# The pass over adj and its transpose for row and edge sums also multiplies the first random-walk aggregate, in eight open PSUM banks

## The chip, the core and the metric

The kernel runs on one core of one Trainium2 chip. Its time is the device time of one launch in microseconds (us). Each number for a kernel is the median of several runs. The profile is of one execution apart from those runs. The engines are PE (TensorE, the matrix multiply; its weight loads are PEld), DVE (VectorE), ACT (ScalarE), POOL (GpSimd) and SP (SyncE, which here issues nearly all large transfers). `SPq` and `PEq` in a row are the queues of an engine: its transfer issues and its sequencer.

## What is computed

A node matrix x (4096 x 128, float32) passes through eight blocks, four on a graph and four feed-forward. All four graph blocks use the same dense adjacency matrix adj (4096 x 4096, float32, 64 MB). What matters here is the first graph block, and a sum that the second needs:

```python
# block 0, graph; X = layernorm(x), S = adj
R = S + eye(N); R = R / R.sum(-1, keepdims=True)
Xf = Xa = X; Z = 0
for n in range(2):
    A = top_p_attention(Xa, W1, W2, W3)
    Xf = R @ Xf
    Xa = A @ Xa
    Z = Z + Xf @ U1[n].T + Xa @ U2[n].T
```

The kernel needs the row sums of adj for R (`rowsum`), and for block 1 the sum over each row of adj times its transpose, elementwise: `edge[i]` is the sum over j of adj[i, j] * adj[j, i]. It computes R @ Xf as (adj @ Xf + Xf) / (rowsum + 1).

## The kernel before

Everything is float32. adj lies in memory in two layouts, `adj_n` (its rows on partitions) and `adj_t` (transposed). Both are cut as [8 column chunks k][4 quarters q][128 partitions][8 tiles t][512 columns]. So the 32 tiles of 128 rows are numbered q * 8 + i, and one tile over all 4096 columns is 2 MB: 8 pieces of 2 KB on each partition.

The program is a series of stages. A stage has its own buffers and semaphores, its code for each engine, and a barrier of all engines at its end (L42). Nothing of one stage runs beside another.

The stages that the change touches, in the order in which they run:

- `in` loads x and some constants.
- `rs` is `row_sums`. For each of 32 tiles SP loads the tile of adj_n into `a[q]` (L377) and the tile of adj_t into `b[q]` (L379), four slots of each, after the slot's last use (`used[q]`). ACT copies a onto itself and accumulates the row sum into `part` (L388). DVE multiplies b by a (L400), accumulates into `parte`, and copies both sums to `edge` and `rowsum` (L404, L405), which frees the slot. PE has no work.
- `b0load`, then `b0r` (two small DVE operations that make `rinv` from `rowsum`), `b0n` (the layer norm of x into `xa[0]`), `b0c` and `b0d` (copies, the second into `xf`).
- `b0g10` is the first `aggregate`: it reads all of adj_t again (64 MB), 32 loads of 2 MB with 16 KB in a piece (L330, L334), in four slots. For each of 8 column chunks PE multiplies 32 tiles (L346: stationary a node tile of xf, moving 512 columns of adj_t) into one of two PSUM banks; ACT copies the bank to `fT` (L356).
- `b0g20` (`to_nodes`: PE transposes at L247, DVE works on the banks at L1724 and L1725), `b0g30` (`to_channels`: PE L219, ACT L226, DVE L232), `b0u10` (the product with U1), and then `b0g11`, the second aggregate, and the same again.

A float32 matmul stands in the trace as two records, so an aggregate of 256 matmuls has 512 records on PE and 512 on PEld.

Of the kernel before, what the change touches and what calls it, by code (L numbers as in the profile page):

```python
# [101 lines left out]
def flat(ap):  # L102
    return ap.rearrange("p a b -> p (a b)")
# [256 lines left out]
def row_sums(nc, name, adj_n, adj_t, rowsum, edge):  # L360

    with Stage(nc, name) as st:
        a = [st.sb(f"a{q}", [P, NCH, CH]) for q in range(NQ)]
        b = [st.sb(f"b{q}", [P, NCH, CH]) for q in range(NQ)]
        part = st.sb("part", [P, NQ])
        parte = st.sb("parte", [P, NQ])
        loaded = [st.sem(f"loaded{q}") for q in range(NQ)]
        used = [st.sem(f"used{q}") for q in range(NQ)]
        summed = st.sem("summed")
        step = st.sem("step")  # L370
        with nc.Block() as block:
            @block.sync
            def _(sp):
                with sp.Fori(0, JT) as i:
                    for q in range(NQ):
                        sp.wait_ge(used[q], i + 1)
                        sp.dma_start(a[q][:, :, :], adj_n[:, q, :, bass.ds(i, 1), :]  # L377
                                     .rearrange("k p o c -> p (k o) c")).then_inc(loaded[q], 16)
                        sp.dma_start(b[q][:, :, :], adj_t[:, q, :, bass.ds(i, 1), :]  # L379
                                     .rearrange("k p o c -> p (k o) c")).then_inc(loaded[q], 16)  # L380

            @block.scalar
            def _(act):
                with act.Fori(0, JT) as i:
                    for q in range(NQ):
                        act.wait_ge(loaded[q], i * 32 + 32)
                        act.wait_ge(used[q], i + 1)
                        act.activation(flat(a[q][:, :, :]), flat(a[q][:, :, :]), ACT.Copy,  # L388
                                       accum_out=part[:, q:q + 1]).then_inc(summed, 1)

            @block.vector
            def _(dve):
                for q in range(NQ):
                    dve.sem_inc(used[q], 1)
                chain = Chain(dve, step)
                with dve.Fori(0, JT) as i:
                    chain.loop(i, NQ)
                    for q in range(NQ):
                        dve.wait_ge(summed, i * NQ + q + 1)
                        chain.step(dve.scalar_tensor_tensor(  # L400
                            flat(b[q][:, :, :]), flat(a[q][:, :, :]), 1.0, flat(b[q][:, :, :]),
                            ALU.mult, ALU.mult, accum_out=parte[:, q:q + 1]))
                        at = i + q * JT
                        dve.tensor_copy(edge[:, bass.ds(at, 1)], parte[:, q:q + 1])  # L404
                        dve.tensor_copy(rowsum[:, bass.ds(at, 1)], part[:, q:q + 1]).then_inc(used[q], 1)  # L405
                chain.end(JT)
# [1289 lines left out]
def block0(nc, d, x, ident, ones_row):  # L1696
    with Stage(nc, "b0") as st:
# [8 lines left out]
        vector_steps(nc, "b0r", lambda dve, chain: (  # L1706
            chain.step(dve.tensor_scalar(rinv[:, :], d["rowsum"][:, :], 1.0, None, ALU.add)),
            chain.step(dve.reciprocal(rinv[:, :], rinv[:, :]))))
# [3 lines left out]
        with Stage(nc, "b0f") as s2:  # L1712
            fT = s2.sb("fT", [P, N])
# [4 lines left out]
                dve.tensor_copy(xf[:, :, :], xa[0][:, :, :])))  # L1718
            for n in range(2):
                aggregate(nc, f"b0g1{n}", d["adj_t"], xf, fT)  # L1720
# [274 lines left out]
def adj_ffn_network(nc, d, out, first=0, last=8):  # L1995
    with Stage(nc, "net") as st:
# [9 lines left out]
        if first <= 2:  # L2006
            row_sums(nc, "rs", d["adj_n"], d["adj_t"], rowsum, edge)
# [102 lines left out]
```

## Time and profile before

| | us |
|---|---|
| median of 3 runs | 9530.75 |
| lowest, highest | 9519.87, 9544.86 |
| profiled execution, its own time | 9552.74 |
| its span | 9551.0 |

| engine | busy us | share of the span |
|---|---|---|
| PE | 6370.4 | 67% |
| DVE | 5023.7 | 53% |
| ACT | 2046.6 | 21% |
| POOL | 91.5 | 1% |

The profiled execution lies 22 us over the median. The shares are means over stages of very different kinds: in the first 410 us PE has no work, and the stage is one of transfers, ACT and DVE. What a change in one stage is worth has to be read there.

### The profile page before, as it was taken

The numbers are of one execution on the slowest core, as the hardware profiler recorded it, in microseconds if no ns is written. First come the engines' busy times: TensorE is split into PE (matmuls) and PEld (weight loads), VectorE is DVE, ScalarE is ACT, GpSimd is POOL, SyncE is SP. The second block draws the span as 40 slices with busy tenths as digits, with TensorE's granted clock in tenths as the row PEclk, the third lists the DMA queues.
The fourth block names the chain that finished last, engine by engine and source line by source line (L and its number), as shares of the span: only waits on it lengthen the run. The fifth ranks groups of instructions, "written<-read, shape, count | busy, mean of one in ns | idle before, by whom it ended". The sixth has DMA issues, their size and how long they took to land. (4 is left out here: it accounts for less than half of the span.)

```text
span 9551.0 us, 73248 instructions
## 1 busy us (share of the span) xinstructions
PE 6370.4 (67%) x20922; PEld 3087.6 (32%) x20922; DVE 5023.7 (53%) x12020; ACT 2046.6 (21%) x2367; POOL 91.5 (1%) x150
## 2 busy tenths in 40 slices
PE   0099666666555555510495699799763986989988
PEld 0044344444333333310342122333321333534443
DVE  3400577777588888878407911444128887140022
ACT  2200233332222222200000055222022332100023
POOL 0000000000000000000000000000000000000000
PEclk9999666666666666655696799899875777889979
DMA  9767000000000000000250000000600000007600
GB/s 336 276 242 281 1 1 1 1 1 1 1 1 1 1 1 1 1 0 0 79 213 20 0 1 1 19 0 0 250 34 0 0 0 10 0 41 271 260 0 9
DMA packets 103275, 562.23 MB, mean 59 GB/s; under 512 B 7465, under 2 KB 9275, under 8 KB 77116
## 3 DMA queue, kind: packets, MB, share of 16 engines
q1 hardware_dynamic: 100580, 552.48, 15.6%
q10 hardware_dynamic: 2280, 5.74, 0.2%
q14 instruction: 341, 2.79, 0.1%
q8 instruction: 74, 1.21, 0.1%
HBM read 556.10 MB, written 2.10 MB: 58 GB/s over the span
## 5 line engine op out<-in xcount | busy, mean ns | idle before, releaser
L597 PE MATMUL b0a_lg<-b0q_kT,b0a_q 64*128 64x512 f32 x1024 | 917.0, 1074 | 454.4 <-ACT b0a_logit L649 449.4
L346 PE MATMUL b0g_bank<-b0g_slot,b0f_xf 128*128 128x512 f32 x1024 | 448.6, 599 | 478.6 <-DMA b0g_slot<-in_adj_t 472.3
L597 PEld LDWEIGHTS b0a_lg<-b0q_kT,b0a_q 64*128 64x128 f32 x1024 | 319.1, 326 | 962.6 <-ACT b0a_logit L649 543.8
L624 PE MATMUL b0a_acc<-b_xa,b0a_probT 128*128 128x128 f32 x4096 | 606.1, 299 | 0.0
L690 DVE MAX8 b0a_cand<-b0a_logit 128x8 f32<-128x64 f32 (+1 forms) x3072 | 582.8, 238 | 36.4 <-ACT b0a_logit L649 28.9
L436 DVE SCALAR_TENSOR_TENSOR b0a_cscr<-b0a_cexp,b0a_small 128x512 f32<-128x512 f32 (+1 forms) x832 | 515.8, 620 | 145.5 <-ACT b0a_logit L649 129.2
L624 PEld LDWEIGHTS b0a_acc<-b_xa,b0a_probT 128*128 128x128 f32 x4096 | 559.7, 212 | 15.3 <-ACT b0a_probT L663 15.3
L605 PE MATMUL b0a_acc<-b0a_ones,b0a_count 128*1 128x1 f32 x128 | 12.1, 164 | 722.0 <-DVEq L749 722.0
L649 ACT ACTIVATE b0a_logit<-b0a_lg 128x1024 f32<-128x1024 f32 x256 | 255.6, 1023 | 869.8 <-DVEq L778 505.9
L346 PEld LDWEIGHTS b0g_bank<-b0g_slot,b0f_xf 128*128 128x128 f32 x1024 | 195.1, 192 | 730.6 <-DMA b0g_slot<-in_adj_t 472.5
L612 PE MATMUL b0a_tr<-net_ident,b0a_prob 128*128 128x128 f32 x2048 | 373.1, 322 | 70.8 <-DVEq L777 49.9
L663 ACT ACTIVATE b0a_probT<-b0a_tr 128x512 f32<-128x512 f32 x512 | 305.9, 597 | 480.0 <-PE b0a_tr L612 480.0
L1545 PE MATMUL g2s_y_ps<-g2s_hc,net_ident 128*128 128x512 f32 x512 | 365.4, 865 | 62.5 <-DVE g2s_hc L1616 62.5
L612 PEld LDWEIGHTS b0a_tr<-net_ident,b0a_prob 128*128 128x128 f32 x2048 | 298.0, 169 | 165.4 <-issue 115.1
L1172 DVE TENSOR_TENSOR f1w_act_out<-f1w_act_out,f1w_gt 128x512 f32<-128x512 f32 (+1 forms) x192 | 131.8, 686 | 368.6 <-ACT f1w_act_out L1154 368.6
L1611 DVE TENSOR_TENSOR_SCAN g2s_h<-g2s_dA,g2s_state,g2s_dbu 128x1024 f32<-128x1024 f32 x128 | 306.8, 2397 | 4.5
L768 DVE MATCH_REPLACE8 b0a_logit<-b0a_keep,b0a_prob 128x1024 f32<-128x1024 f32 x256 | 306.6, 1209 | 0.0
L1255 PE MATMUL f1e_sc<-f1b_kr,f1b_qr 32*128 32x512 f32 (+3 forms) x1152 | 221.1, 858 | 109.8 <-DVE f1e_part L1266 83.9
L1400 ACT ACTIVATE f1k_pT<-f1k_sc 128x2048 f32<-128x2048 f32 (+2 forms) x144 | 249.8, 1735 | 203.2 <-PE f1k_sc L1367 203.2
L774 DVE SCALAR_TENSOR_TENSOR b0a_prob<-b0a_logit,b0a_small,b0a_prob 128x4096 f32<-128x4096 f32 x64 | 287.0, 4485 | 2.3
L400 DVE SCALAR_TENSOR_TENSOR rs_b<-rs_a,rs_b 128x4096 f32<-128x4096 f32 x32 | 141.6, 4425 | 256.1 <-ACT rs_a L388 256.1
L1724 DVE TENSOR_TENSOR b0f_xf<-b0g_bank,b0f_xf 128x512 f32<-128x512 f32 x16 | 11.1, 692 | 478.3 <-PE b0g_bank L247 477.8
(607 smaller groups left out, 10013.4 us busy)
## 6 DMA issues: line engine op xcount, KB each, us to landing
b0g_slot<-in_adj_t SPq DMA_DIRECT2D x64, 2048.0 KB, 8.5
rs_a<-in_adj_n SPq DMA_DIRECT2D x32, 2048.0 KB, 19.5
rs_b<-in_adj_t SPq DMA_DIRECT2D x32, 2048.0 KB, 21.1
g1a_slot<-in_adj_t SPq DMA_DIRECT2D x32, 2048.0 KB, 8.5
g2g_slot<-in_adj_t SPq DMA_DIRECT2D x32, 2048.0 KB, 8.4
g3a_slot<-in_adj_n SPq DMA_DIRECT2D x32, 2048.0 KB, 8.4
g3c_slot<-in_adj_t SPq DMA_DIRECT2D x32, 2048.0 KB, 8.6
net_x<-in_x SPq DMA_DIRECT2D x2, 2048.0 KB
```

What stands on the lines that cost most here:

```text
L346: last = pe.matmul(bank[b][:, :], a[:, q * JT + t, :], slot[q][:, t, :], start=q == 0 and t == 0, stop=q == NQ - 1 and t == JT - 1)
L436: chain.step(dve.scalar_tensor_tensor(scratch, value, r["TRIAL"], value, ALU.is_gt, ALU.mult, accum_out=r["MASS"]), aside)
L597: last = pe.matmul(lg[:, c // 2 % 2, c % 2 * CH:(c % 2 + 1) * CH], q[s][:, :], kT[:, c * CH:(c + 1) * CH], start=True, stop=True)
L612: last = pe.transpose(tr[g % 2][:, j * P:(j + 1) * P], prob[s][:, at:at + P], ident)
L624: last = pe.matmul(acc[s], probT[:, n * P:(n + 1) * P], xa[:, n, :], start=n == 0, stop=n == NT - 1)
L649: act.activation(logit[s][:, h * 1024:(h + 1) * 1024], lg[:, h % 2, :], ACT.Copy).then_inc(lg_taken, 1)
L663: act.activation(probT[:, g * CH:(g + 1) * CH], tr[g % 2][:, :], ACT.Copy).then_inc(turned_taken, 1)
L690: yield dve.max(cand[s][:, c, :], logit[s][:, c * chunk:(c + 1) * chunk])
L768: last = dve.match_replace(out=g[:, seg], in_to_replace=keep[:, n, :], in_values=k[:, seg], imm_value=MARK)
L774: chain.step(dve.scalar_tensor_tensor(k, g, r["EDGE"], k, ALU.is_gt, ALU.mult, accum_out=r["KEPT"]))
L1545: last = pe.matmul(y_ps[d][:, c * CH:(c + 1) * CH], ident, hc[m % 2][:, c * CH:(c + 1) * CH], start=n == 0, stop=n == S - 1)
L1611: dve.tensor_tensor_scan(h[m % 2][:, :], dA[m % 2][:, :], dbu[:, :], state[:, m:m + 1], ALU.mult, ALU.add).then_inc(h_ready, 1)
```

## The change

`row_sums` becomes `row_sums_and_first`, and moves. It is now called in block 0 behind `b0d`, where `xf` is ready, and `b0r` stands behind it. The call of `aggregate` for n = 0 is gone.

In the new stage the loads and their four slots are as before. PE takes each tile b[q] too: for each of the 8 column chunks c it multiplies `b[q][:, c, :]` by the node tile of xf into `bank[c]`. So all eight banks stay open over all 32 tiles. Behind the last tile ACT copies the four even banks into `fT`, and DVE the four odd ones. The sums are accumulated straight into `rowsum` and `edge`. The product of DVE goes over a, not over b, which PE reads. Slot a[q] is free when DVE is done (`multiplied`), slot b[q] when PE is done (`weighed`). All loops are unrolled. `fT` now shares memory with `xa[1]`, which is not in use yet.

```diff
-def row_sums(nc, name, adj_n, adj_t, rowsum, edge):
+def row_sums_and_first(nc, name, adj_n, adj_t, x, outT, rowsum, edge):
...
+        bank = [st.ps(f"bank{c}", [P, CH]) for c in range(NCH)]
...
+        tiles = [(i, q, q * JT + i) for i in range(JT) for q in range(NQ)]
...
             def _(sp):
-                with sp.Fori(0, JT) as i:
-                    for q in range(NQ):
-                        sp.wait_ge(used[q], i + 1)
-                        sp.dma_start(a[q][:, :, :], adj_n[:, q, :, bass.ds(i, 1), :]
...
+                for i, q, t in tiles:
+                    if i:
+                        sp.wait_ge(multiplied[q], i)
+                    sp.dma_start(a[q][:, :, :], adj_n[:, q, :, i:i + 1, :]
+                                 .rearrange("k p o c -> p (k o) c")).then_inc(loaded[q], 16)
+                    if i:
+                        sp.wait_ge(weighed[q], i)
+                    sp.dma_start(b[q][:, :, :], adj_t[:, q, :, i:i + 1, :]
+                                 .rearrange("k p o c -> p (k o) c")).then_inc(loaded[q], 16)
+
+            @block.tensor
+            def _(pe):
+                for n, (i, q, t) in enumerate(tiles):
+                    pe.wait_ge(loaded[q], 32 * (i + 1))
+                    for c in range(NCH):
+                        last = pe.matmul(bank[c][:, :], x[:, t, :], b[q][:, c, :], start=n == 0, stop=n == NT - 1)
+                    last.then_inc(weighed[q], 1)
+                pe.drain().then_inc(neighbours, 1)
...
+                for i, q, t in tiles:
+                    act.wait_ge(loaded[q], 32 * (i + 1))
+                    act.activation(flat(a[q][:, :, :]), flat(a[q][:, :, :]), ACT.Copy,
+                                   accum_out=rowsum[:, t:t + 1]).then_inc(summed, 1)
+                act.wait_ge(neighbours, 1)
+                for c in range(0, NCH, 2):
+                    act.activation(outT[:, c * CH:(c + 1) * CH], bank[c][:, :], ACT.Copy)
...
+                for n, (i, q, t) in enumerate(tiles):
+                    dve.wait_ge(summed, n + 1)
+                    dve.scalar_tensor_tensor(flat(a[q][:, :, :]), flat(a[q][:, :, :]), 1.0, flat(b[q][:, :, :]),
+                                             ALU.mult, ALU.mult, accum_out=edge[:, t:t + 1]).then_inc(multiplied[q], 1)
+                dve.wait_ge(neighbours, 1)
+                for c in range(1, NCH, 2):
+                    dve.tensor_copy(outT[:, c * CH:(c + 1) * CH], bank[c][:, :])
...
             for n in range(2):
-                aggregate(nc, f"b0g1{n}", d["adj_t"], xf, fT)
+                if n:
+                    aggregate(nc, f"b0g1{n}", d["adj_t"], xf, fT)
```

On PE, at the place of the first aggregate (rs_bank are the eight banks, b0g_bank those of the old stage), the difference of the two programs is:

```order
-L344 ISA
-L346 MATMUL b0g_bank<-b0g_slot,b0f_xf 128x512 x32
-L344 REGISTER_ALU
-L346 MATMUL b0g_bank<-b0g_slot,b0f_xf 128x512 x32
-L340 REGISTER_ALU
-L340 COMPARE_AND_BRANCH
-L326 UNCONDITIONAL_BRANCH
+L386 UNCONDITIONAL_BRANCH
+L391 MATMUL rs_bank<-rs_b,b0f_xf 128x512 x256
+L373 UNCONDITIONAL_BRANCH
```

A loop of four turns over two banks, 32 matmuls to a bank in one turn, has become one straight row of 256 matmuls on the tiles of the new stage.

On DVE, behind the copy into `xf`, the new stage and `b0r` now stand ahead of the first `to_nodes` (b_xa is `fT` now, b_rinv is `rinv`):

```order
+L405 UNCONDITIONAL_BRANCH
+L409 SCALAR_TENSOR_TENSOR rs_a,net_edge<-rs_a,rs_b 128x4096 x32
+L413 COPY b_xa<-rs_bank 128x512 x4
+L373 UNCONDITIONAL_BRANCH
+L1698 UNCONDITIONAL_BRANCH
+L1725 TENSOR_SCALAR b_rinv<-net_rowsum 128x32
+L1726 RECIPROCAL b_rinv<-b_rinv 128x32
+L1697 UNCONDITIONAL_BRANCH
```

The 64 small copies of the sums are gone, and four copies out of PSUM have come at the stage's end.

## Rows read from the trace of the kernel before

**Rows 1.** The page, transfer issues: count, KB each, median us from issue to landing.

```profile
b0g_slot<-in_adj_t SPq DMA_DIRECT2D x64, 2048.0 KB, 8.5
rs_a<-in_adj_n SPq DMA_DIRECT2D x32, 2048.0 KB, 19.5
rs_b<-in_adj_t SPq DMA_DIRECT2D x32, 2048.0 KB, 21.1
```

**Rows 2.** Stretches: length, busy PE, PEld, DVE, ACT, POOL; granted clock, DMA share, GB/s.

```profile
722.00:729.00 7.00, 0.00 (x0) 0.00 (x0) 0.00 (x0) 0.00 (x0) 0.00 (x0) 0.64 0.94 358
731.00:738.00 7.00, 7.00 (x14) 3.06 (x13) 0.00 (x0) 0.00 (x0) 0.00 (x0) 0.77 1.02 435
...
500.00:680.00 180.00, 177.09 (x410) 77.22 (x409) 0.00 (x0) 3.58 (x6) 0.00 (x0) 1.00 0.74 280
30.00:200.00 170.00, 0.00 (x0) 0.00 (x0) 65.75 (x56) 57.06 (x32) 0.00 (x0) 1.00 1.02 347
200.00:390.00 190.00, 0.00 (x0) 0.00 (x0) 75.13 (x64) 64.47 (x36) 0.00 (x0) 1.00 1.02 354
```

**Rows 3.** Timeline of stage rs: start us, duration us, instruction, [idle before].

```profile
12.48 0.41 SPq L377 DMA_DIRECT2D rs_a<-in_adj_n  x1
...
30.34 1.28 ACT L388 ACT_TABLE_LOAD   x1 [30.34 <-DMA rs_b<-in_adj_t]
...
189.44 0.15 DVE L405 COPY net_rowsum<-rs_part 128x1 f32 x1
...
197.88 6.85 SPq L377 DMA_DIRECT2D rs_a<-in_adj_n  x1
...
402.15 3.62 ACT L388 ACTIVATE rs_a<-rs_a 128x4096 f32<-128x4096 f32 x1 [6.80 <-DMA rs_b<-in_adj_t]
...
405.89 4.43 DVE L400 SCALAR_TENSOR_TENSOR rs_b<-rs_a,rs_b 128x4096 f32<-128x4096 f32 x1 [5.68 <-ACT rs_a L388]
...
410.57 0.15 DVE L405 COPY net_rowsum<-rs_part 128x1 f32 x1
411.46 0.83 SPq L121 DMA_DIRECT2D b_w<-in_L_W  x2
```

**Rows 4.** Timeline of the first aggregate, the next stage, and the second aggregate's start.

```profile
453.83 2.42 SPq L330 DMA_DIRECT2D b0g_slot<-in_adj_t  x4
462.17 30.61 PE L346 MATMUL b0g_bank<-b0g_slot,b0f_xf 128*128 128x512 f32 x64 [462.17 <-DMA b0g_slot<-in_adj_t]
...
493.04 27.73 PE L346 MATMUL b0g_bank<-b0g_slot,b0f_xf 128*128 128x512 f32 x64 [0.25 <-issue]
...
691.60 3.68 PE L247 MATMUL b0g_bank<-net_ident,b0f_fT 128*128 128x128 f32 x32 [1.54 <-PEq L42]
...
730.07 29.79 PE L346 MATMUL b0g_bank<-b0g_slot,b0f_xf 128*128 128x512 f32 x64 [10.11 <-DMA b0g_slot<-in_adj_t]
```

**Rows 5.** The queue waits of SP from 440 to 730 us: total, times, longest.

```profile
SPq L334 <- PE b0g_bank L346: 189.0, 28, 15.8
```

**Rows 6.** Timeline of the weight loads of that aggregate, at its start and later.

```profile
463.19 0.34 PEld L346 LDWEIGHTS b0g_bank<-b0g_slot,b0f_xf 128*128 128x128 f32 x1 [0.52 <-issue]
...
489.19 0.19 PEld L346 LDWEIGHTS b0g_bank<-b0g_slot,b0f_xf 128*128 128x128 f32 x1 [0.24 <-issue]
```

**Rows 7.** Stretches behind the end of PE's work at 695.3 us (columns as in Rows 2).

```profile
697.00:700.00 3.00, 0.00 (x0) 0.00 (x0) 2.86 (x5) 0.00 (x0) 0.00 (x0) 1.00 0.00 0
700.00:702.00 2.00, 0.00 (x0) 0.00 (x0) 1.90 (x4) 0.00 (x0) 0.00 (x0) 0.53 0.00 0
...
734.00:736.00 2.00, 2.00 (x5) 0.76 (x4) 0.00 (x0) 0.00 (x0) 0.00 (x0) 0.94 0.94 401
```

**Rows 8.** Timeline of the stages behind the aggregate: transposes and copies out of PSUM.

```profile
692.26 0.69 DVE L1724 TENSOR_TENSOR b0f_xf<-b0g_bank,b0f_xf 128x512 f32<-128x512 f32 x1 [239.30 <-PE b0g_bank L247]
...
704.76 6.41 PE L219 MATMUL b0g_bank<-net_ident,b0f_xf 128*128 128x128 f32 x32 [9.48 <-PEq L42]
705.88 0.60 ACT L226 ACTIVATE b0f_fT<-b0g_bank 128x512 f32<-128x512 f32 x1 [15.06 <-PE b0g_bank L219]
706.73 0.69 DVE L232 COPY b0f_fT<-b0g_bank 128x512 f32<-128x512 f32 x1 [2.90 <-PE b0g_bank L219]
```

More of the change, by code:

```diff
@@ L364, in row_sums @@
         b = [st.sb(f"b{q}", [P, NCH, CH]) for q in range(NQ)]
-        part = st.sb("part", [P, NQ])
-        parte = st.sb("parte", [P, NQ])
+        bank = [st.ps(f"bank{c}", [P, CH]) for c in range(NCH)]
         loaded = [st.sem(f"loaded{q}") for q in range(NQ)]
-        used = [st.sem(f"used{q}") for q in range(NQ)]
+        multiplied = [st.sem(f"multiplied{q}") for q in range(NQ)]
+        weighed = [st.sem(f"weighed{q}") for q in range(NQ)]
         summed = st.sem("summed")
-        step = st.sem("step")
+        neighbours = st.sem("neighbours")
+        tiles = [(i, q, q * JT + i) for i in range(JT) for q in range(NQ)]
         with nc.Block() as block:
@@ L373, in _ @@
             def _(sp):
-                with sp.Fori(0, JT) as i:
-                    for q in range(NQ):
-                        sp.wait_ge(used[q], i + 1)
-                        sp.dma_start(a[q][:, :, :], adj_n[:, q, :, bass.ds(i, 1), :]
-                                     .rearrange("k p o c -> p (k o) c")).then_inc(loaded[q], 16)
-                        sp.dma_start(b[q][:, :, :], adj_t[:, q, :, bass.ds(i, 1), :]
-                                     .rearrange("k p o c -> p (k o) c")).then_inc(loaded[q], 16)
+                for i, q, t in tiles:
[7 more added lines that the diff above has]
+                                 .rearrange("k p o c -> p (k o) c")).then_inc(loaded[q], 16)
@@ L382, in _ @@
+            @block.tensor
[6 more added lines that the diff above has]
+                pe.drain().then_inc(neighbours, 1)
             @block.scalar
             def _(act):
[L384 to L389, printed above, removed]
+                for i, q, t in tiles:
[5 more added lines that the diff above has]
+                    act.activation(outT[:, c * CH:(c + 1) * CH], bank[c][:, :], ACT.Copy)
@@ L391, in _ @@
             @block.vector
             def _(dve):
[L393 to L405, printed above, removed]
@@ L406, in _ @@
-                chain.end(JT)
+                for n, (i, q, t) in enumerate(tiles):
[5 more added lines that the diff above has]
+                    dve.tensor_copy(outT[:, c * CH:(c + 1) * CH], bank[c][:, :])
@@ L1704, in block0 @@
                             (w2[:, :], d["L0_W2"]), (w3[:, :], d["L0_W3"])])
-        vector_steps(nc, "b0r", lambda dve, chain: (
-            chain.step(dve.tensor_scalar(rinv[:, :], d["rowsum"][:, :], 1.0, None, ALU.add)),
-            chain.step(dve.reciprocal(rinv[:, :], rinv[:, :]))))
         norm(nc, "b0n", x, xa[0], None, ident, 1e-5)
@@ L1712, in block0 @@
         with Stage(nc, "b0f") as s2:
-            fT = s2.sb("fT", [P, N])
+            fT = flat(xa[1][:, :, :])
             xf = s2.sb("xf", [P, NT, C])
@@ L1718, in block0 @@
                 dve.tensor_copy(xf[:, :, :], xa[0][:, :, :])))
+            row_sums_and_first(nc, "rs", d["adj_n"], d["adj_t"], xf, fT, d["rowsum"], d["edge"])
+            vector_steps(nc, "b0r", lambda dve, chain: (
+                chain.step(dve.tensor_scalar(rinv[:, :], d["rowsum"][:, :], 1.0, None, ALU.add)),
+                chain.step(dve.reciprocal(rinv[:, :], rinv[:, :]))))
             for n in range(2):
-                aggregate(nc, f"b0g1{n}", d["adj_t"], xf, fT)
+                if n:
+                    aggregate(nc, f"b0g1{n}", d["adj_t"], xf, fT)
                 def normed(dve, chain, k, bank):
@@ L2005, in adj_ffn_network @@
         load(nc, "in", [(flat(x[:, :, :]), d["x"]), (sel[:, :], d["sel"])])
-        if first <= 2:
-            row_sums(nc, "rs", d["adj_n"], d["adj_t"], rowsum, edge)
         stages = [lambda: block0(nc, d, x, ident_, ones_row),
```

## The prediction, made before the changed kernel ran

> **What bounds the kernel now.** Stages follow each other with barriers between them, so each of the two stages concerned is read for itself.
>
> Stage rs first, by stretches. From 30 to 390 us the share of the DMA engines is 1.02, at 347 and 354 GB/s, while DVE is busy about 40% and ACT a third of the time, and PE not at all [rows 2]. No engine is busy even half the time: the loads are the bound. The timeline agrees. The first tile has landed at 30.34 us and the last at 402.15 us [rows 3], so a tile of 4 MB comes every (402.15 - 30.34) / 31 = 12.0 us. The slots are not what holds the loads back: DVE frees the slot of tile 12 at 189.6 us, and SP issues the next load into it at 197.88 us [rows 3], 8 us later. A load lands 19.5 to 21.1 us after its issue, against 8.5 us in the aggregate [rows 1]; several loads are queued.
>
> The aggregate second. There the granted clock is at 2.4 GHz (1.00), PE is busy for 177.09 of 180 us, and the DMA share is only 0.74 [rows 2]. SP waits for PE 28 times, 189.0 us in all [rows 5]. This stage is bound by PE, and its 64 MB of loads fit beside it. So one stage has full loads and an idle PE, and the other a full PE and spare loads.
>
> **What is removed.** The first aggregate, from SP's first issue at 453.83 us to the first transpose of the next stage at 691.60 us [rows 4]: 237.8 us. That contains 8.3 us of waiting for the first load, the 256 matmuls, and one barrier. Nothing else runs beside it, so all of it leaves the path. The 64 copies of sums in rs and the table loads of ACT go as well, but they lie under the loads and give nothing.
>
> **What is added on PE, tile by tile.** 32 matmuls (64 records) take 27.73 us at 2.4 GHz [rows 4], so the 8 matmuls of a tile take 6.93 us. At 1.2 GHz a weight load follows every 0.52 + 0.34 = 0.86 us instead of every 0.43 us [rows 6]; with 16 records in a tile that is 13.8 us. A tile comes every 12.0 us. At the high clock PE works 6.93 us and then waits 5.1 us.
>
> Does the clock hold through such gaps? PE ended a short job at 691.60 + 3.68 = 695.3 us [rows 4]. The granted clock was still 1.00 to 700 us and then near 0.50 [rows 7], some 5 us after the end. So a gap of 5.1 us is about long enough to lose it. The way back: the second aggregate began low at 730.07 us and was at 0.94 between 734 and 736 us [rows 4, 7]; its first 64 records took 29.79 us, those of the first aggregate 30.61, where 27.73 is the time at the high clock: 2.1 and 2.9 us lost in the ramp [rows 4]. So a burst that starts low is 2.1 to 2.9 us longer, 9.0 to 9.8 us, and the gap behind it shrinks to some 2 to 3 us, in which the clock held behind 695.3 us. Either way PE ends its tile before the next has landed. I take a mixture of the two, 6.93 to 9.8 us, and 8 us for the last tile. All of it lies beside the loads.
>
> [...]
>
> **Do the loads stay as they are?** The same 64 transfers of 2 MB in the same pieces go through the same queue of SP. What is new there is one wait more per tile: behind `multiplied` the load of b waits for `weighed`, and everything later in SP's queue waits with it. But b's slot was last used by a tile whose successors are three tiles of loads away. DVE ends its product 3.62 + 0.19 + 4.43 us after the landing, about 8.2 us [rows 3], and 8 us were still left to the reissue. PE, with 6.93 to 9.8 us, is ready at nearly the same moment, and b is issued behind a, some 6 us later. The wait is covered by 8 us or more. If PE needed 13.8 us for a tile, the cover would shrink with each tile and be used up. As for PE's reads beside the loads, the nearest rows show a DMA rate of 435 GB/s with PE at work and 358 GB/s just before, without it [rows 2]. The second contains the start of the loads, so this shows no gain, only that no loss is seen. I put the loads at 0, with +1% (4 us) for noise.
>
> **The end of the stage.** Let the last tile land at L (402.15 us before). Before, DVE's last copy ended at 410.72 us, L + 8.6, and the next stage began 0.7 us later [rows 3]. Now PE ends at L + 6.9 to 9.8, and DVE its product at L + 8.2. Then DVE copies four banks, 0.69 us each [rows 8] and some 0.03 between them, 2.9 us, and ACT four at 0.60 us [rows 8] beside it. That ends at L + 11.1 (PE at the high clock) to L + 12.9 (a low start). So the stage is 2.5 to 4.3 us longer; I take 3.4.
>
> **Behind it.** `b0r` is only moved. In `b0g20` PE came out of the aggregate at the high clock, and DVE had its first bank 0.66 us after the first transpose; where PE starts low, ACT has its bank after 1.12 us [rows 4, 8]. Now PE has been idle for some 5 us ahead of it and may start low: +0.5 us. The rest of the stage is paced by DVE.
>
> **The sum.** -237.8 + 3.4 + 0.5 = -233.9 us. The profiled span of 9551.0 us becomes 9317 us. That execution took 9552.74 us, 22 us over the median of 9530.75, and nothing in these stages explains the difference, so the step is taken from the median: 9530.75 - 233.9 = 9297 us.
>
> **Rival A, PE becomes the bound of the pass.** If the clock stays low through all bursts, PE needs 32 * 13.8 = 442 us from the first landing, 17.9 us after the first issue. With 3.1 us for drain and copies the stage ends 463 us after its first issue, against 398.2 us before (410.72 - 12.48). That is +65: -237.8 + 65 + 0.5 = -172, or 9358 us. For it: the gap of 5.1 us. Against it: a PE at 13.8 us a tile would have no gaps at all, and without gaps the clock was high within 4 to 6 us in both aggregates [rows 4, 7]. The state undoes itself.
>
> **Rival B, the loads slow down.** All code of the stage is now straight, so PE's 1024 records (matmuls and weight loads), SP's issues and the rest must be fetched while 4 slots of loads are queued, and PE reads the slots while they fill. A single late fetch would cost about the landing time of a queued load, 20 us [rows 1]. PE has slack of 5 us a tile for it; SP has the loads already queued. If one or two come through, or if the loads run 5 to 10% slower over 390 us, the time is 20 to 39 us longer: 9327 us for the middle. Against it: at 280 GB/s beside a busy PE nothing is seen [rows 2].
>
> **Rival C, slower than before.** Each matmul now goes to another bank, where 32 in a row went to the same one. If changing the bank with the group left open stalled PE, PE would bound the pass. The point from which this decides: 17.9 + 32 T + 3.6 = 398.2 + 237.8 gives T = 19.2 us a tile, 2.4 us a matmul, where the high clock gives 0.87 and the low one 1.72. With a stall of 1 us a matmul at the low clock T is 21.8 us, the stage is 320 us longer, and the time 9613 us. The nearest row is the 0.25 us of idle time at a change of bank in the aggregate [rows 4], which contains a drain and a wait. At 0.25 us a matmul and the high clock T is 8.9 us, still hidden.
>
> **Rival D, the gain isn't there.** The second reading could stay in the program. The order of instructions excludes it: the 256 matmuls stand in the new stage, and the first aggregate is gone.
>
> **Chances.** The forecast 0.87, A 0.04, B 0.08, C 0.01, D nothing. The forecast's own range is -240 to -215 us off the median, with the runs' own spread of about 12 us to either side: 9272 to 9320 us. To leave out no more than two in ten it could end there; for the unknown price of B I let it reach 9335 us. A change of 0.3% is 29 us, about what can be told from none here. Faster by more than that: 0.98; within it: 0.01; slower: 0.01.
>
> **What would show it.** In the profile after, the new stage has a DMA share near 1.0 at about 350 GB/s, from its first issue near 53 us to about 455 us, with PE busy for 220 to 310 us of it. ACT waits for the load of b in every tile, every 12.0 us. The first aggregate's 237.8 us are missing, and the second is unchanged at 27.73 us for 64 records. Right on the clock: bursts of 6.9 to 9.8 us. Wrong: bursts of 13.8 us without gaps (A); more than 12.3 us between landings, or SP waiting for PE (B, C).

## The result and the profile after

| | before | after |
|---|---|---|
| median, us | 9527.3 | 9373.77 |
| lowest, highest | 9519.87, 9544.86 | 9364.02, 9386.03 |
| span of the profiled execution | 9551.0 | 9380.5 |

The changed kernel takes 0.9831 of the time of the kernel before, with a 95% interval from 0.9817 to 0.9845. That is 153.5 us faster by the medians and 170.5 us by the two profiled spans. The forecast was 9297 us and its range ended at 9335 us. So the direction was right, and the size was wrong by 77 us.

**The new stage did what was forecast.** First its stretches, with the columns of [rows 2]:

```profile
70.00:240.00 170.00, 121.42 (x222) 49.80 (x223) 62.07 (x28) 51.82 (x28) 0.00 (x0) 0.86 1.01 346
240.00:430.00 190.00, 135.84 (x259) 55.09 (x257) 70.94 (x32) 59.35 (x32) 0.00 (x0) 0.86 1.02 356
```

The transfers are as busy as in the stage before (1.02 at 347 and 354 GB/s there), and PE now works 71% of that time beside them. The timeline shows its bursts, one for each tile, the first and last among them (start, duration, idle time before):

```profile
52.55 0.38 SPq L379 DMA_DIRECT2D rs_a<-in_adj_n  x1
...
69.91 8.63 PE L391 MATMUL rs_bank<-rs_b,b0f_xf 128*128 128x512 f32 x16 [69.91 <-DMA rs_b<-in_adj_t]
...
135.14 10.15 PE L391 MATMUL rs_bank<-rs_b,b0f_xf 128*128 128x512 f32 x16 [3.07 <-DMA rs_b<-in_adj_t]
...
170.67 7.13 PE L391 MATMUL rs_bank<-rs_b,b0f_xf 128*128 128x512 f32 x16 [1.44 <-DMA rs_b<-in_adj_t]
...
443.73 9.45 PE L391 MATMUL rs_bank<-rs_b,b0f_xf 128*128 128x512 f32 x16 [4.97 <-DMA rs_b<-in_adj_t]
...
453.27 2.48 DVE L413 COPY b_xa<-rs_bank 128x512 f32<-128x512 f32 x4 [1.38 <-PEq L393]
...
458.03 5.66 PE L247 MATMUL b0g_bank<-net_ident,b_xa 128*128 128x128 f32 x32 [4.85 <-PEq L42]
...
495.72 2.07 PE L346 MATMUL b0g_bank<-b0g_slot,b0f_xf 128*128 128x512 f32 x2 [9.60 <-DMA b0g_slot<-in_adj_t]
```

`b_xa` and `b0f_fT` share memory, so the output of the stage carries the first name here. Every gap of PE ends with a load of b. A tile comes every (443.73 - 69.91) / 31 = 12.06 us, where it was 12.0. The transposes that followed the first aggregate begin at 458.03 us in place of 691.60 [rows 4], 233.6 us earlier. The second aggregate begins at 495.72 us in place of 730.07, 234.4 us earlier. The sum in the prediction, for the profile, was 233.9.

**The rest was given back where no line was changed.** Three places of the timeline, before and then after: the first product of the first attention stage, the transposes behind that stage, and the stage behind the second one.

```profile
1026.91 2.10 PE L597 MATMUL b0a_lg<-b0q_kT,b0a_q 64*128 64x512 f32 x3 [1.96 <-POOL b0a_q L588]
...
2412.28 5.99 PE L219 MATMUL b0g_bank<-net_ident,b_xa 128*128 128x128 f32 x32 [4.59 <-PEq L42]
...
4125.31 2.00 PE L929 MATMUL b0wr_bank<-b0q_kT,b0w_qb 64*128 64x512 f32 x4 [1.05 <-PEq L42]
```

```profile
792.44 1.38 PE L604 MATMUL b0a_lg<-b0q_kT,b0a_q 64*128 64x512 f32 x2 [1.96 <-POOL b0a_q L595]
...
2209.25 5.35 PE L219 MATMUL b0g_bank<-net_ident,b_xa 128*128 128x128 f32 x32 [4.56 <-PEq L42]
...
3955.48 1.52 PE L936 MATMUL b0wr_bank<-b0q_kT,b0w_qb 64*128 64x512 f32 x3 [1.05 <-PEq L42]
```

The lead is 234.5 us at the first place, 203.0 at the second, 169.8 at the third, and 170.5 at the end. So each of the two attention stages became some 32 us longer.

The waits in the first attention stage tell where. Before (1027 to 2405 us) and after (792 to 2203 us), with columns: total us, times, longest:

```profile
ACT b0a_logit L649 <- DVEq L778: 248.1, 30, 9.6
...
PE b0a_lg L597 <- ACT b0a_logit L649: 206.1, 30, 8.2
...
DVE b0a_logit L768 <- issue: 80.3, 32, 3.8
```

```profile
ACT b0a_logit L656 <- DVEq L785: 284.9, 30, 9.8
...
PE b0a_lg L604 <- ACT b0a_logit L656: 243.0, 30, 8.4
...
DVE b0a_logit L775 <- issue: 117.1, 33, 4.0
```

PE waits 37 us more for ACT, ACT waits 37 us more for DVE, and DVE is idle 37 us more ahead of L775, where it waits for nothing that the profile shows ("issue"). Over both stages the view of that line has, before and after:

```profile
  issue: 160.2, 64
```

```profile
  issue: 232.5, 65
```

That is 72 us more. The stages became 31.4 + 33.2 = 64.6 us longer.

What stands ahead of L775? It is the first work in the second arm of an If. For each tile of 128 rows DVE compares a count with a limit: with too many failed rows it would search whole rows (the first arm, some 200 instructions), otherwise it goes on with the candidates (the second arm). With these inputs it takes the second arm each time, so it jumps over the first. The loop holds two copies of this code, A and B, one for each buffer, and the tables below give the mean jump in each. Two turns before, one behind the other, and then one after:

```profile
1381.21 0.09 DVE L768 MATCH_VALUE_LOAD b0a_logit<-b0a_keep,b0a_prob 128x8 f32 x1 [1.42 <-issue]
```

```profile
1424.35 0.09 DVE L768 MATCH_VALUE_LOAD b0a_logit<-b0a_keep,b0a_prob 128x8 f32 x1 [3.71 <-issue]
```

```profile
1200.47 0.09 DVE L775 MATCH_VALUE_LOAD b0a_logit<-b0a_keep,b0a_prob 128x8 f32 x1 [3.78 <-issue]
```

Before, the turns alternate all through the loop between 1.4 and 3.7 us: one copy is cheap, the other dear. After, both copies are dear in both stages. In the trace's records the jump alone, from the start of the branch to the start of the next instruction, takes 0.54 us in a cheap turn and 2.8 to 2.9 on average in a dear one. 31 turns more at 2.3 us are 71 us.

The change didn't touch this code, but it moved it. Ahead of it DVE now has 28 instructions more (29 in the compiled program), since its loops in the new stage are unrolled.

### The profile page after: what moved, and what is told of

The parts are those of the page before. It is cut to its first block and busy times, and to the rows that moved or that the text cites. A ratio compares the mean times of both kernels' runs of the same rounds, so it can differ in the third digit from the quotient of the medians.

```text
span 9380.5 us, 72696 instructions
## 1 busy us (share of the span) xinstructions
PE 6431.7 (69%) x20922; PEld 3108.5 (33%) x20922; DVE 5015.9 (53%) x11960; ACT 2032.9 (22%) x2355; POOL 93.4 (1%) x150
## 3 DMA queue, kind: packets, MB, share of 16 engines
q8 instruction: 77, 1.26, 0.1%
## 5 line engine op out<-in xcount | busy, mean ns | idle before, releaser
L443 DVE SCALAR_TENSOR_TENSOR b0a_cscr<-b0a_cexp,b0a_small 128x512 f32<-128x512 f32 (+1 forms) x832 | 515.1, 619 | 153.5 <-ACT b0a_logit L656 137.5
L391 PE MATMUL rs_bank<-rs_b,b0f_xf 128*128 128x512 f32 x512 | 273.9, 696 | 179.2 <-DMA rs_b<-in_adj_t 179.2
L775 DVE MATCH_REPLACE8 b0a_logit<-b0a_keep,b0a_prob 128x1024 f32<-128x1024 f32 x256 | 306.6, 1209 | 2.3 <-issue 2.3
L409 DVE SCALAR_TENSOR_TENSOR rs_a<-rs_a,rs_b 128x4096 f32<-128x4096 f32 x32 | 141.6, 4426 | 258.8 <-ACT rs_a L399 258.8
L1389 PE MATMUL f1k_acc<-f1k_pT,f1b_v 128*64 128x512 f32 (+3 forms) x1152 | 260.0, 572 | 0.4 <-POOL f1k_pT L1416 0.4
```

The lines of the kernel that those rows point to most:

```text
L391: last = pe.matmul(bank[c][:, :], x[:, t, :], b[q][:, c, :], start=n == 0, stop=n == NT - 1)
L443: chain.step(dve.scalar_tensor_tensor(scratch, value, r["TRIAL"], value, ALU.is_gt, ALU.mult, accum_out=r["MASS"]), aside)
L775: last = dve.match_replace(out=g[:, seg], in_to_replace=keep[:, n, :], in_values=k[:, seg], imm_value=MARK)
L1389: last = pe.matmul(acc[g % 2][odd][at:at + 64, lo:CH], v[:, hd // 2, b, (1 - odd) * HD:(1 - odd) * HD + 64], pT[u % 2][:, hd, lo:CH], star ...
```

## The experiments

My theory was that **the place of DVE's code** decides what the jump costs. The rival, for the first four kernels, was that something else in the new stage slows what follows. The edit is a number of one-column memsets into a scratch buffer that nothing reads. They stand ahead of DVE's first tile in `rs`, where it waits for that tile's loads, in both kernels (the expectation of the kernel before with 93 says "behind its loop"; the edit has them ahead of it). The tables count the DVE instructions that stand ahead of the attention code beyond those of the kernel before. Each ratio is to the kernel before measured beside that kernel, and its median was between 9527.3 and 9552.6 us from one set of runs to the next. So a difference of two medians from different sets is uncertain by 10 to 25 us.

**The kernel before, moved by the same 28 instructions.**

```diff
+        idle = st.sb("idle", [P, 28])
...
                 chain = Chain(dve, step)
+                for n in range(28):
+                    dve.memset(idle[:, n:n + 1], 0.0)
                 with dve.Fori(0, JT) as i:
```

> The kernel before with 28 one-column memsets of DVE into a scratch tile of their own, in stage rs, where DVE waits some 18 us for the first load anyway. They cost nothing there; what they change is that all later code of DVE stands 28 instructions further on, which is where the fused kernel has it. Theory 1, the place of DVE's code: in the two attention stages the idle time of DVE behind the jump over the unused branch (160 us in 64 jumps before, 232 us after) rises to about 230 us, and the time to about 9527 + 66 = 9593 us. Theory 2, the attention stages are slower in the fused kernel by its data, its semaphores or the state in which PE is left: 9527 us, unchanged, and 160 us.

Measured: 9628.48 us, 1.0087 [1.0068, 1.0106] of before, 92 us slower than the 9536.4 beside it. The profiled span is 73.5 us longer (9624.5 against 9551.0). The line's idle time:

```profile
  issue: 231.2, 65
```

28 memsets, 0.83 us of work inside a wait, cost 92 us, and the idle time is that of the changed kernel. The new stage isn't needed for the loss. The idle time makes up 71 of the 92 us, or of the 73.5 between the profiles.

**The changed kernel, moved by 100, 228 and 56 more.** Here with 100:

```diff
+                for n in range(100):
+                    dve.memset(idle[:, n:n + 1], 0.0)
                 for n, (i, q, t) in enumerate(tiles):
```

A packet of the page's queue `q14` held 8192 bytes (2.79 MB in 341 before). The 64 bytes an instruction are an estimate from the queue `q8`: 3 packets of 16.4 KB more after, for 768 records more of PE. Both are shown behind the table.

> The fused kernel with 100 one-column memsets of DVE into a scratch tile, in the wait for the first load of the fused stage, so that DVE's later code stands 128 instructions further on than in the kernel before, one fetch of 8192 bytes at the 64 bytes an instruction that the packets suggest. Theory 1, if the place counts modulo such a fetch: the idle time behind the jumps falls from 232 to about 160 us and the time to about 9374 - 66 = 9308 us. Theory 1 with another period: some other time between 9230 (all jumps short) and 9374. Theory 2: 9374 us, unchanged, and 232 us.

> The same with 228 memsets: 256 instructions further on than in the kernel before. Theory 1: the idle time behind the jumps is about 160 us and the time about 9308 us, whether the period is 128 or 256 instructions; if it is 256, this run does it and the one with 100 does not. Theory 2: 9374 us, unchanged.

> The same with 56 memsets, so that DVE's later code stands 84 instructions further on than before, a place that neither kernel has tried. Theory 1: a long jump idles some 2.25 us more than a short one, and there are 32 of each of the two copies in the loop in all, so the time is one of 9374 (both long), about 9302 to 9308 (one copy short in each stage) and about 9230 us (both short), or between where the two stages differ. Theory 2: 9374 us.

| kernel | more than before | median us | ratio [95%] | idle ahead of the line, us | jump in copies A, B of stage 1; A, B of stage 2, us |
|---|---|---|---|---|---|
| before | 0 | 9527.3 | | 160.2 | 0.55, 2.85; 2.87, 0.54 |
| after | 28 | 9373.77 | 0.9831 [0.9817, 0.9845] | 232.5 | 2.91, 2.79; 2.82, 2.81 |
| before + 28 | 28 | 9628.48 | 1.0087 [1.0068, 1.0106] | 231.2 | 2.82, 2.86; 2.82, 2.84 |
| after + 56 | 84 | 9303.27 | 0.9750 [0.9733, 0.9766] | 156.4 | 2.24, 0.54; 0.53, 2.89 |
| after + 100 | 128 | 9285.08 | 0.9729 [0.9703, 0.9754] | 158.7 | 0.54, 2.84; 2.79, 0.54 |
| after + 228 | 256 | 9291.45 | 0.9739 [0.9722, 0.9756] | 159.0 | 0.54, 2.85; 2.79, 0.54 |

At 0, 128 and 256 the same copies are cheap; at 84 the other ones; at 28 none. More instructions made the changed kernel 70 to 89 us faster by the medians, 91 to 101 us by the profiled spans. The pattern comes back after 128 instructions, which fits code that is fetched in blocks of 128, or of a number that divides it. The page's queue of instruction fetches moves about 8 KB in a packet, before and after (columns: packets, MB, share):

```profile
q14 instruction: 341, 2.79, 0.1%
```

```profile
q14 instruction: 328, 2.69, 0.1%
```

That is 2.79 MB / 341 = 8.2 KB, and each full packet of the trace has 8192 bytes. How many instructions are in it? The new stage has straight code of PE, and the views give PE's records and the packets of both instruction queues for the same 370 us of it:

```profile
70.00:440.00 370.00, 264.40 (x496) 107.85 (x496) 137.44 (x62) 114.88 (x62) 0.00 (x0) 0.86 1.01 349
```

```profile
q8 instruction: 4, 0.07, 0.1%
q14 instruction: 2, 0.02, 0.0%
```

In the first 450 us of before, where PE has no work, `q8` has no packet and `q14` has 2. So I take `q8` for PE's. Over the whole page it has, before and after:

```profile
q8 instruction: 74, 1.21, 0.1%
```

```profile
q8 instruction: 77, 1.26, 0.1%
```

A packet of it holds 1.26 MB / 77 = 16.4 KB. In the stage 4 of them came for 992 records of PE, 66 bytes for each. In the whole program 3 more came, 49 KB, where the change has 192 matmuls of four records more in its code, 768: 64 bytes for each. If an instruction of DVE is as long as one of PE, which no run shows by itself, a packet of 8192 bytes is 128 instructions, and that is the distance after which the pattern comes back.

A dear jump contains a fetch. From 1421.0 to 1424.4 us of before, in the turn of 3.71 us above, `q14` has

```profile
q14 instruction: 1, 0.01, 0.9%
```

and from 1379.6 to 1381.3 us, in the turn of 1.42 us, it has none. The trace's records give the same for every turn of before: in each of the 30 jumps over 2 us one such packet begins, 0.99 to 1.28 us behind the branch's start, and in none of the 34 under 0.7 us. After, all 61 jumps over 2 us have one, or two. The number of packets over the whole page doesn't follow the loss: it is lower after. What counts is whether DVE has to wait for one.

**The same 28 behind the attention stages**, in `b0wr`, where DVE waits for PE. And **the kernel before, unchanged, once more.**

```diff
+                    for n in range(28):
+                        dve.memset(idle[:, n:n + 1], 0.0)
                     dve.wait_ge(acc_ready, 1)
```

> The changed kernel with 28 further one-column memsets on DVE, placed behind both attention stages (in the stage b0wr, where DVE waits 12.5 us for PE). Theory 1 (only the place of the attention stages' own code counts, so what follows them can't matter to them): DVE's idle time ahead of L775 stays at 232 us, 65 times, the attention stages keep their length, and the time is that of the changed kernel, 9374 us within 0.3%. Theory 2 (the length of DVE's whole program counts, or the sum of its parts, wherever the instructions stand): the idle time falls towards 160 us, as it did with 100 memsets ahead, and the time to about 9300 us.

Measured: 9376.81 us, 0.9817 [0.9791, 0.9842], as without them. The idle time is 233.0 us in 65 times, and all jumps in the loops are dear as they were. What follows the code doesn't matter to it, and the whole program's length doesn't either. The equal time is in part luck: in the profile the stage behind the attention stages begins 16 us later than in the changed kernel (3971.50 against 3955.48 us), and a stage of block 1 is 25 us shorter (the last section). Of the 16 us, 6 are there ahead of the attention stages already; all 16 are open.

> The kernel before, unchanged, to see what a second profile of the same program repeats. Theory 1 (the pattern of dear jumps belongs to the program): the idle time ahead of L768 is 160 us within 2 us, with the same one copy of two dear in each stage, and the landmarks behind the attention stages agree with the first profile within 5 us. If instead they differ by 10 to 20 us, the rest by which the padded kernels differ from the sum (17 us less, 20 us more) is no effect of the edits.

Measured: 9540.93 us, 1.0003 [0.9988, 1.0019]. The idle time is 159.9 us, with the same copies cheap: the pattern belongs to the program. Landmarks of the two profiles differ by up to 7 us (at the stage behind the attention stages 4119.61 against 4125.31), a little more than expected. So differences of that size between single profiles say nothing.

**112 more.** By then I had a window for the cheap places: some 45 of every 128.

> The changed kernel with 84 memsets ahead of the attention stages, so 112 DVE instructions more than before. By the four places tried so far (0, 28, 84 and 128 more than before, with 256 like 128) a jump is cheap, 0.5 us rather than 2.8, where its source lies in a stretch of about 45 of every 128 instructions; the two copies of a stage are 33 and 41 instructions apart in that count, so that both can lie in it. Theory 1 with that pattern: at 112 both copies of the first stage are cheap, and in the second stage at least one; the idle time ahead of the jump's target falls from 232.5 us to about 95 us (both stages) or 125 (one copy of the second still long), and the time to 9374 - 138 = 9236 us, or 9270. Theory 2 (always at least one copy is long, as in all places tried): the idle time is 157 us or more, and the time 9285 us or more.

Measured: 9303.69 us, 0.9744 [0.9728, 0.9760]; idle time 169.7 us; jumps of 0.54, 2.79; 2.79, 1.31 us. The theory missed, and the rival's bounds (157 us, 9285 us) held: copy B of stage 1 stayed dear, and stage 2 brought a value in between.

**Without the jump.** Both arms are the candidates' path, so the search of whole rows is left out of the attention stages. It isn't taken with these inputs.

```diff
-                    chain.branches(fails > cap, whole, candidates, passed)
+                    chain.branches(fails > cap, candidates, candidates, passed)
```

> The changed kernel without the branch that DVE jumps over: both arms of the If hold the candidates' path, so the jump is over some 14 instructions in place of some 204 (the search of whole rows, which no row of these inputs takes there, is left out). Theory 1 (the jump is dear because its target has to be fetched first): no long jump is left, the idle time ahead of its target falls from 232.5 us to 90 us or less, and the time to about 9374 - 140 = 9234 us. Theory 2 (the 2.3 us are the If's own, a register read or the branch, and go with its place only by chance): the idle time stays above 155 us, and the time above 9285 us.

Measured: 9195.75 us, 0.9636 [0.9620, 0.9652], 178 us less than the changed kernel. The If, the register read and the compare are all still there. The idle time:

```profile
  issue: 70.5, 64
```

No jump over the arm is dear; in the loops, over some 15 to 20 instructions, it takes 0.20 to 0.22 us. So the 2.3 us belong to the distance and the place, not to the If. It is 162 us less idle time than after. Another 25 us come from a stage of block 1 in which no line differs (the last section). Between the profiles the two make up 187 of 189.6 us.

**The branch cut in two,** to shorten the jumps and keep all of the computation:

```diff
+                    chain.branches(fails > cap, lambda: search_all(1), lambda: None, passed)
                     chain.branches(fails > cap, whole, candidates, passed)
```

Here `search_all(1)` is the first half of the search (`bisect`), and `whole` now holds the second.

> The changed kernel with its whole computation, but with the branch that DVE jumps over cut in two: two Ifs on the same condition, so that in place of one jump over some 204 instructions there are two over some 104 and 101. Theory 1 (a jump is dear only where its target is more than one block of 128 instructions ahead, or nearly so): no jump is long, two at 0.2 to 0.6 us each replace one at 2.8; over 60 turns the idle time around them falls from 174 us to 25 to 80, and the time to between 9225 and 9280 us. Theory 2 (any jump over the end of a block fetches anew at 2.3 us): two jumps over half the distance cross as many ends as one did, there are as many long ones as before or more, and the time is 9350 us or above.

Measured: 9368.0 us, 0.9816 [0.9792, 0.9841], nothing gained. The edit of the next kernel adds 40 memsets to this one.

> The same with 40 one-column memsets ahead of the attention stages, so the code lies elsewhere. Theory 1 (jumps over some 100 instructions are cheap from every place): the time is that of the kernel with the divided branch within 15 us, and no jump is long. Theory 2 (these too are cheap only from some places): in at least one copy of a stage a jump is long, which gives 15 times 2.3 = 35 us more or less than without the memsets.

Measured: 9314.27 us, 0.9764 [0.9740, 0.9787], 54 us less than without the 40 memsets. In both kernels theory 1, that jumps over half the distance are cheap, missed, and theory 2 held: 9350 us or above in the first, a jump that is long in one copy of each loop in the second. In the first kernel, in all four copies, the jump over 104 instructions takes 0.53 us, and the next one, which starts 0.7 us later, over 101, takes 2.2 to 2.3. In the second kernel one copy of each loop has 0.54 and 0.21, the other 0.5 and 2.3. So half the distance doesn't make a jump cheap by itself. The reading that fits all of this: a jump within a block takes 0.2 us, one over the end of a block 0.54, and one over two ends, or over an end shortly after another, has to wait for a fetch.

**A place computed from that reading.** I counted the instructions of each program, and took the place of the blocks' ends as the one unknown. One range of it (six neighbouring values of 128) sorted the jumps of the loops at the six places above into cheap and dear, with 2.24 us taken as dear and the 1.31 us left between. By it 93 more instructions should make all four cheap.

> The changed kernel with 65 memsets ahead of the attention stages, 93 DVE instructions more than before. Theory 1, now with numbers: DVE's code comes in blocks of 128 instructions; a jump over the end of one block costs 0.5 us, one over two ends (or one that follows within a microsecond on another over an end) 2.2 to 2.9. With one assumed place of the blocks' ends this sorts the four jumps of the loops at all the places measured (0, 28, 84, 112, 128 and 256 more). By it all four jumps cross one end only where 89 or 90 to 95 or 97 instructions are added. So at 93 no jump of the loops is long, the idle time ahead of the jump's target falls from 232.5 us to 90 to 100, and the time to 9285 - 69 = 9216 us, within 20 us. Theory 2 (the pattern found is only a description of the places tried): one or two of the four stay long, the idle time is 125 us or more, and the time 9250 us or more.

> The kernel before with 93 memsets on DVE in the stage rs, behind its loop, and nothing else changed. Theory 1 (the same rule, and a matter of the place alone, not of the change): the idle time ahead of the jump's target falls from 160.2 us to 90 to 100, and the time by about 69 us, less some 5 us for the memsets themselves: 9537 - 64 = 9473 us, within 20 us. Theory 2: the idle time stays at 125 us or more and the time at 9500 us or more.

| kernel | more than before | median us | ratio [95%] | jump in A, B; A, B, us |
|---|---|---|---|---|
| after + 65 | 93 | 9259.51 | 0.9703 [0.9686, 0.9720] | 1.05, 0.54; 0.54, 2.84 |
| before + 93 | 93 | 9517.88 | 0.9975 [0.9962, 0.9988] | 1.22, 0.54; 0.55, 2.85 |

Half right, and in the numbers the rival's side held: the idle times are 132.7 and 135.5 us (125 or more), the times over 9250 and 9500 us. In stage 1 no jump is dear any more, for the first time. The idle time in that stage (waits, 801 to 2200 us) is less than half of the changed kernel's 117.1:

```profile
DVE b0a_logit L778 <- issue: 53.1, 32, 2.2
```

In stage 2 copy B stayed dear, against my count, in both kernels alike (so `before + 93` gained 28 us in place of 64). Still, `after + 65` is the fastest kernel that keeps the whole computation: 114 us less than the change as made by the medians, 109 by the profiled spans.

**The count, and not the rule, was wrong.** The places can be counted in the compiled programs, with the labels of branches left out. By that count the changed kernel has 29 more, not 28, and the branch of copy B in stage 2 stands at 54 of 128 in `after + 65` and at 53 in `before + 93`. Let blocks of 128 begin at 64. Then its jump over 204 goes over two ends, at 64 and at 192, and has to be dear. With this one place all the jumps in the loops of every kernel here are sorted: over no end 0.20 to 0.22 us, over one 0.52 to 2.3, over two 2.79 to 2.91 (means of a copy). It also gives why some are half covered. These four branches stand shortly behind the beginning of a block:

| kernel, copy | place of 128 | from the block's beginning to the branch, us | jump, us | sum |
|---|---|---|---|---|
| after + 56, A of stage 1 | 66 | 0.28 | 2.24 | 2.5 |
| after + 84, B of stage 2 | 73 | 1.21 | 1.31 | 2.5 |
| before + 93, A of stage 1 | 74 | 1.30 | 1.22 | 2.5 |
| after + 65, A of stage 1 | 75 | 1.45 | 1.05 | 2.5 |

The sum is the same each time. Where 2.9 us or more have passed, the jump over one end takes 0.54. So the figures read as if the next block is on its way from the moment the engine enters one, and there some 2.5 us later, while a block beyond it is only asked for by the jump. The second jump of the divided branch fits too: it starts about 0.2 us behind the landing of the first in a new block, and takes 2.2 to 2.3. One kind of jump doesn't fit: at the last tile of stage 1, behind the loop, `before`, `after + 100` and `after + 228` have the branch at 70 or 71, 1.2 to 1.4 us behind a block's beginning, and pay only 0.54 to 0.56. The reading was made after all the runs, with the place of the blocks chosen to fit them, and no run tested it.

**The change at equal places.** The table allows a comparison that the plain result doesn't: after against before + 28 is 9373.77 - 9628.48 = -254.7 us (-245.6 if each is taken from the kernel before beside it), and after + 65 against before + 93 is 9259.51 - 9517.88 = -258.4 us. By the profiled spans it is 9380.5 - 9624.5 = -244.0 and 9271.6 - 9518.0 = -246.4 us. With DVE's code in the same place, to within one instruction, the change is worth 244 to 258 us. That is 10 to 24 us more than the 234 us by which the aggregates moved. Behind the attention stages the two profiles of the first pair are only 216 us apart, so the surplus arises in later stages that the edit doesn't touch, and it is open.

## Why the prediction was right in its terms and wrong in its sum

**What bounds the two stages: right.** After the change every gap of PE ends with a load, the DMA share is 1.01 to 1.02, and in the stage SP waits for no engine.

**The removed 237.8 us and the end of the stage: right.** From its first issue to the last copy the stage takes 453.27 + 2.48 - 52.55 = 403.2 us, against 398.2 before: +5.0, where 3.4 was forecast. From the landing of the last tile on it is 455.75 - 443.73 = 12.0 us against 8.6, so +3.4 as forecast; the row of tiles is 31 times 0.065 = 2.0 us longer, which was put at nothing, and the first tile landed 0.5 us sooner. The step at the next two landmarks was 233.6 and 234.4 us against 233.9. That it came so close is in part luck: the stage was 1.6 us longer than forecast, and the small stages around it were some 2 us shorter.

**The clock in the bursts: right.** 6.93 to 9.8 us were forecast; the bursts take 7.13 to 10.15, three of the 32 over 9.8. The granted clock is 0.86 over the stage. (The prediction's 2.4 and 1.2 GHz stand for granted clocks of 1.00 and 0.50; the traces give these shares alone.) It falls in a gap, or just behind it, and comes back inside the burst. Around the start of the last burst, at 443.73 us (columns as in [rows 2]):

```profile
440.00:442.00 2.00, 0.00 (x0) 0.00 (x0) 0.00 (x0) 0.00 (x0) 0.00 (x0) 0.90 0.21 80
442.00:444.00 2.00, 0.27 (x1) 0.27 (x2) 0.00 (x0) 0.29 (x1) 0.00 (x0) 0.50 0.08 33
444.00:446.00 2.00, 2.00 (x3) 0.91 (x4) 0.00 (x0) 2.00 (x1) 0.00 (x0) 0.50 0.00 0
446.00:448.00 2.00, 2.00 (x3) 0.67 (x2) 0.55 (x1) 1.42 (x2) 0.00 (x0) 0.50 0.00 0
448.00:450.00 2.00, 2.00 (x5) 0.90 (x4) 2.00 (x1) 0.00 (x0) 0.00 (x0) 0.89 0.00 0
450.00:452.00 2.00, 2.00 (x6) 0.95 (x5) 1.89 (x2) 0.00 (x0) 0.00 (x0) 1.00 0.00 0
```

Its weight loads come every 0.86 us in the low part and every 0.43 us in the high one:

```profile
445.60 0.34 PEld L391 LDWEIGHTS rs_bank<-rs_b,b0f_xf 128*128 128x128 f32 x1 [0.52 <-issue]
...
450.02 0.19 PEld L391 LDWEIGHTS rs_bank<-rs_b,b0f_xf 128*128 128x128 f32 x1 [0.24 <-issue]
```

This burst took 9.45 us. (The first aggregate of before also has loads every 0.86 us, from 463.19 to 467.46 us, but with a granted clock of 1.00 in the view, so the share alone doesn't tell PE's pace there.) Most bursts were low for a part only: the shortest took 7.13 us, where a wholly low one would take 13.8 by the 0.86 us of a load. It cost next to nothing here, since the gaps absorbed it; at the last tile DVE waited 1.4 us for PE. Rival A, by which all of it would run low, fell: no burst of 13.8 us occurred.

**Rivals B and C: fell.** A tile every 12.06 us excludes a slowdown of the loads, and 16 records in 7.13 us exclude a price for changing the bank: that is 0.45 us for each, where 64 records to one bank took 27.73 us [rows 4], 0.43 for each.

**The step that failed** is one that the prediction took for granted: the sum has three terms, and all are in the stages that the edit touches. It asks what code must be fetched only for the new stage ("All code of the stage is now straight"), and never whether the later stages, whose code the edit moves, keep their length. For the two attention stages that was a term of zero without a reason or a price. It measured +64.6 us (72 us of idle time of DVE, of which the stages took most). Profiled, -234.4 + 64.6 = -169.8, and the spans differ by -170.5: with this term the sum closes. (In the kernels with memsets it closes to within 3 to 28 us: `after + 228`, the farthest off, has 74 us less idle time than the changed kernel, and its span is 101 us shorter.)

**Could it have been seen?** The loss itself was in the trace of before: 160.2 us of DVE idle at L768 with no one to wait for, in turns of 1.42 and 3.71 us. A pattern that alternates between two copies of the same code, in one order in one stage and in the other order in the next, says that the place of the code decides. And the rival B spoke of late fetches, but only in the new stage, where the code is straight. What would have been right is a term with two bounds: if all cheap turns of the loops become dear, some 30 times 2.3 = +69 us; if all dear ones become cheap, -69. The mechanism was in that trace too: a packet of 8192 bytes in each of the 30 dear jumps, and none in the 34 cheap ones. The size of a block was not: that took the runs with memsets, in which a jump over some 204 instructions is dear from most places, and the pattern comes back after 128.

**The step from profile to median** was a second, smaller error. The difference of medians, -153.5 us, is 17 us less than that of the profiled spans. The profiled execution of before was 25 us over the median of 9527.3, while that of after was 8 us over its own. Taking a step measured between profiles from a median costs an uncertainty of such a size, and the range had 12 us for it. The range has a slip of its own: 240 and 215 us off the median of 9530.75, with 12 us to either side, are 9279 to 9328 us, not 9272 to 9320. It changes nothing here.

## What to carry to other kernels

When a change alters how many instructions an engine has ahead of a loop with branches, the loop has moved, and its jumps can cost something else (here 0.54 or 2.8 to 2.9 us each): look in the profile for idle time that ends with "issue" ahead of the first instruction of an arm, and put both bounds of it in the range. To learn what a change is worth, compare it with the kernel before moved by the same number of instructions; to learn what a place costs, add instructions where the engine waits anyway. Where an arm is hardly ever taken, its length can be paid each time it is jumped over (here up to 2.9 us over some 204 instructions, 0.20 to 0.22 us over 15 to 20), so keep it short.

## What the runs showed of the hardware

- **A jump of DVE** over some 204 instructions takes 0.54 or 2.8 to 2.9 us by its place, seldom something between; over some 15 to 20 instructions within a block it takes 0.20 to 0.22 us. The jump back at the end of the attention loops took 2.8 to 3.0 us on average in every kernel.
- **28 memsets of 0.83 us in all made a kernel 92 us slower**, and 65 made another 114 us faster. The jumps account for 71 of the 92 us, and for 100 of the 114 (idle time 232.5 to 132.7). The rest is open: in the second it contains the 25 us of the next point and a loss of 16 us in the last stages. Landmarks of the repeated profile of before differ by up to 7 us.
- **TensorE's clock in a stage of block 1.** The product `g1p` ran at a granted clock of 0.51 before and after, and at 1.00 in the changed kernel without the jump, with 28 late memsets and with 65, though none of its lines was touched. Its stretch, before and then with the late memsets (columns as in [rows 2]):

```profile
4969.00:5028.00 59.00, 58.95 (x192) 44.91 (x192) 14.51 (x21) 0.00 (x0) 0.00 (x0) 0.51 0.00 1
```

```profile
4816.50:4850.50 34.00, 33.79 (x192) 25.97 (x192) 14.61 (x22) 0.00 (x0) 0.00 (x0) 1.00 0.00 1
```

The same 192 records take 59 us or 34. In both kernels an aggregate at a granted clock of 1.00 ends 1.54 us before the product. In the first the granted clock fell some 1.2 us after the product's start, with PE at work (1.00 in 4968:4970, 0.59 in 4970:4971, 0.50 from 4971 us on), and stayed low to its end; in the second it held to the end. Why wasn't tried. It is a second step, of 25 us, by which an edit elsewhere can move the time.
